# The first head loads between the stores of Q and of K in the projection of an attention layer

## The edit

In the turn of the third chunk (`n == 2`), the wait for the stores of the first two chunks and the 13 loads of the first heads are issued behind the two stores of Q and ahead of the wait for K's parts and the two stores of K, where they were issued behind all four stores. Nothing else is changed.

```diff
                 for q in range(2):
                     sp.wait_ge(part_low, done(n) * 2 - 1 + q)
                     store_parts(n, q, parts[u][q], parts_stored[u])
-                if n == 2:
-                    all_stored(1)
-                    load_heads(sp, groups[0], parts_dram, v_dram, 0, 0, first_loaded, slice(0, 2), slice(0, 2))
+                    if n == 2 and q == 0:
+                        all_stored(1)
+                        load_heads(sp, groups[0], parts_dram, v_dram, 0, 0, first_loaded, slice(0, 2), slice(0, 2))
                 if n == 3:
                     all_stored(2)
                     load_heads(sp, groups[0], parts_dram, v_dram, 0, 0, second_loaded, slice(2, 3), None)
```

## What the kernel has to compute

```python
# x: (4, 2048, 256), H = 16 heads of HD = 16
def attn(x):
    q, k, v = (split_heads(x @ W.T) for W in (Wq, Wk, Wv))
    q, k = rope(q), rope(k)
    scores = einsum('bhqd,bhkd->bhqk', q, k) / HD + causal_mask
    out = einsum('bhqk,bhkd->bhqd', softmax(scores), v)
    return merge_heads(out) @ Wo.T + bo

def ffn(x):                       # 8 experts of 128, the best 2 of each token
    logits = einsum('bsd,ed->bse', normed(x), normed(centroids)) + einsum('bsd,ed->bse', x, w_route)
    gates = top2_softmax(logits)
    h = gelu(einsum('bsd,edh->bseh', x, w1) + b1)
    return einsum('bse,bsed->bsd', gates, einsum('bseh,ehd->bsed', h, w2) + b2)

x = x + attn(layernorm(x))
x = x + ffn(layernorm(x))
```

## Baseline

| | before |
|---|---|
| device time, median of 3 (lowest to highest) | 1644.94 us (1644.3 to 1644.98) |
| time of the profiled execution | 1644.18 us |
| its span in the profile | 1642.4 us |
| TensorE busy | 1585.9 us (97%) |
| ScalarE busy | 1309.0 us (80%) |
| GpSimd busy | 799.1 us (49%) |
| VectorE busy | 760.9 us (46%) |
| DMA over the span | 101 GB/s |

### Its profile

How to read it: one execution, slowest core, us unless ns; L and a number is a source line. 1 busy time by engine, 2 the same in 40 slices (tenths; PEclk the granted TensorE clock), 3 DMA queues, 4 the chain that set the end, 5 groups by cost and what they waited for, 6 DMA issues and landing times. The chain is left out here.

```text
span 1642.4 us, 32034 instructions
## 1 busy us (share of the span) xinstructions
PE 1585.9 (97%) x11815; PEld 856.4 (52%) x11815; DVE 760.9 (46%) x1788; ACT 1309.0 (80%) x1543; POOL 799.1 (49%) x644
## 2 busy tenths in 40 slices
PE   6899999999999999999999999999999999999998
PEld 5543433343333333333433333333588888888887
DVE  7532432334233333333211313133388787887887
ACT  6589999899898999989899999998755555465563
POOL 4653545446445464444542432435455655555552
PEclk9899999999999999999999999999999999999999
DMA  6996574746647366572847726610111212112100
GB/s 234 295 198 169 116 126 130 138 98 113 131 139 136 88 122 124 144 112 91 135 101 165 110 37 136 90 33 8 58 40 46 69 38 75 40 38 77 38 24 31
DMA packets 82749, 167.97 MB, mean 102 GB/s; under 512 B 10588, under 2 KB 39428, under 8 KB 74948
## 3 DMA queue, kind: packets, MB, share of 16 engines
q1 hardware_dynamic: 82628, 166.35, 45.1%
HBM read 99.20 MB, written 67.11 MB: 101 GB/s over the span
## 5 line engine op out<-in xcount | busy, mean ns | idle before, releaser
L921 ACT ACTIVATE b_probs<-bank 128x1024 f32<-128x1024 f32 x1088 | 1009.2, 1116 | 87.5 <-PE bank L744 85.0
L1001 POOL TENSOR_TENSOR b_probs<-b_probs,b_tri 128x512 f32<-128x512 f32 (+1 forms) x320 | 340.6, 1079 | 560.3 <-ACT b_probs L921 560.2
L764 PE MATMUL bank<-b_probs,b_v 128*32 128x512 f32 (+3 forms) x5120 | 582.8, 541 | 14.3 <-POOL b_probs L1001 10.5
L744 PE MATMUL bank<-b_q,b_k 48*128 48x512 f32 (+3 forms) x2560 | 434.7, 420 | 11.0 <-DMA b_v<-v_dram 6.9
L744 PEld LDWEIGHTS bank<-b_q,b_k 48*128 48x128 f32 x2560 | 204.4, 185 | 401.6 <-ACT b_probs L921 246.4
L1894 POOL TENSOR_TENSOR c_hid<-c_hid,c_hid 128x512 fp32r<-128x512 f32 x128 | 165.4, 1293 | 184.0 <-ACT c_hid L1858 183.4
L1855 ACT ACTIVATE c_hid<-bank,c_b 128x512 f32<-128x512 f32 x128 | 88.3, 690 | 187.8 <-PE bank L1740 184.9
L1936 DVE SCALAR_TENSOR_TENSOR c_acc<-bank,c_gates,c_acc 128x256 f32<-128x256 f32 x448 | 191.7, 474 | 68.4 <-PE bank L1773 68.0
L764 PEld LDWEIGHTS bank<-b_probs,b_v 128*32 128x32 f32 x5120 | 110.7, 108 | 203.7 <-issue 149.6
L1251 DVE STREAM_TRANSPOSE b_o<-bank 128x512 f32<-128x512 f32 x64 | 45.9, 717 | 353.5 <-PE bank L764 353.5
L1773 PE MATMUL bank<-c_w,c_hid 128*128 128x256 f32 x1536 | 209.5, 285 | 0.1
(11 more groups left out here) (140 smaller groups left out, 1153.1 us busy)
## 6 DMA issues: line engine op xcount, KB each, us to landing
parts_dram<-a_parts SPq DMA_DIRECT2D x64, 512.0 KB, 7.9
b_q<-parts_dram SPq DMA_DIRECT2D x90, 256.0 KB, 8.6
b_k<-parts_dram SPq DMA_DIRECT2D x90, 256.0 KB, 18.8
v_dram<-a_v SPq DMA_DIRECT2D x16, 1024.0 KB, 5.0
b_v<-v_dram SPq DMA_DIRECT2D x15, 1024.0 KB, 24.8
a_x<-x SPq DMA_DIRECT2D x16, 512.0 KB, 3.9
att_dram<-b_on SPq DMA_DIRECT2D x256, 32.0 KB, 1.7
c_att_sb<-att_dram SPq DMA_DIRECT2D x16, 512.0 KB, 4.5
```

The lines of the kernel that those rows point to most:

```text
L744: mm = pe.matmul(scores_slot(m)[:, side, part.columns], k_sb[g % 2][of, pair, part.keys], q_sb[g % 2][of, pair, part.tokens], start=True, ...
L764: mm = pe.matmul(bank[2 * HD * j:2 * HD * (j + 1), 6 + half[chunk], part.queries], v_heads[g % 2][:, part.kb, j, :], probs[(2 * n + j // 2 ...
L921: nc.scalar.activation(probs[m % PB][:], scores_slot(m), ACT.Exp, scale=1.0 / HD).then_inc(probs_ready, 1)
L1001: nc.gpsimd.tensor_tensor(of, of, tri_sb[:].unsqueeze(2).to_broadcast([P, 2, len(steps[n].masked), P]), ALU.mult).then_inc(probs_masked, 1)
```

## Measured

The kernel needs nearly the same time, 0.37% more.

| | before | after |
|---|---|---|
| device time, median of 20 | 1644.96 us | 1651.61 us |
| lowest to highest | 1641.0 to 1650.56 us | 1647.31 to 1654.39 us |
| ratio to before, 95% interval | | 1.0037 (1.0028 to 1.0046) |
| time of the profiled execution | 1644.18 us | 1647.31 us |
| its span | 1642.4 us | 1645.5 us |

A forecast was written before the change was run, and what follows sets the result against it. The prediction took the fifth chunk's Q cast, waiting for the K stores, to delay the first exponential by 6 us, with TensorE 97% busy afterwards: 1644.9 + 6 = 1651 us, range 1646.5 to 1653.5 us.

The forecast's parts named there:

- the other side: At SyncE's K stores: not queued behind the loads and landed by 61 us, the cast stays, loads give 1 us, 1644 us.
- The 6 us are carried to the end: From the attention's first exponential, near 76 us instead of 70.03 us, the delay of 6 us lasts to the kernel's end.

## Afterwards

### Why the prediction was right

The main cause of the measured outcome, +6.65 us (1644.96 to 1651.61 us, where 1651 us was predicted): the third chunk's two K stores now stand behind 13 loads in SyncE's order. The fifth chunk's Q cast on ScalarE, which writes the high part of Q into the staging buffers of the third chunk, waits for them because the stores of Q and of K are counted on one semaphore; it runs at 67.60 us where it ran at 60.54 us. With the cast every step up to the first exponential of the attention is late, which came 5.97 us later. Three runs show it. With Q and K counted apart and the changed order kept, the cast was back in place and the ratio to the kernel before fell from 1.0037 to 1.0010. With the cast alone made late, in the kernel before and with no transfer moved, the kernel took 1650.99 us, a ratio of 1.0049. With the K stores issued on ScalarE's queue, 6.7 us earlier, the cast ran 6.8 us earlier and the kernel took 1643.71 us, a ratio of 0.9999.

Point by point:

- The loads were to start near 50 us and to land near 66 us. They started at 49.87 us and the scores began at 64.97 us. Right.
- The earlier loads were to be worth 1 us at most, since ScalarE wasn't ready for the first exponential much before the scores came. Right: with the K stores on ScalarE's queue the loads landed 1.2 us earlier than before, the first exponential came 0.7 us earlier and the time did not change.
- The K stores were to be issued near 58.3 us and to land between 66 and 69 us, the cast to run near 67.5 us and the first exponential near 76 us. Measured: issued at 58.26 us, landed by 67.5 us, the cast at 67.60 us, the exponential at 76.00 us. Right.
- It was to end on the other side, at 1644 us, if the K stores didn't queue behind the loads. They do in one queue. On ScalarE's queue they didn't, and the kernel took 1643.71 us, that of the kernel before (1643.8 us).
- "The 6 us are carried to the end, because TensorE is 97% busy afterwards" held in size, but is the weak step: it left TensorE's clock out. The 5.97 us at the first exponential were 4.83 us at an instruction at 1112 us that both programs have, because TensorE ran 2.6 us less at half rate behind the later start. In the profiled executions of six variants this distance, too, went with the half rate behind the first exponential: with 50 extra matrix products ahead of the first scores, whose results nothing reads, it lasted 9.8 us, as before (10.0 us), and 7.2 of 7.3 us were still there; with 59 products there was none, and 3.9 of 6.6 us were. Near 1150 us the clock then took 1.5 us from the distance in the changed kernel's trace, and added 1.4 us in that of the kernel whose cast alone was late; in the other five variants, where it was that of the kernel before, the distance stayed within 0.1 us. So the profiled execution ends only 3.1 us later than that of before, the median of twenty 6.65 us later. That 6 us came so near to 6.65 us is in part luck: the clock took 1.1 us, and by difference some 1.8 us were added in the median behind 1112 us, which no trace of the changed kernel shows.

The Trainium skill, "TensorE: Matmul & The Clock Gate", section "Terms", puts the penalty of throttled time at that time multiplied by (1 - K/N), which is half of it at half rate. The traces agree roughly where TensorE set the pace: 2.6 us less of it gave 1.1 us, and 3.6 us less near 1150 us gave 1.5 us, where an estimate by that rule is 1.3 and 1.8 us. They don't where it waited for ScalarE: with 59 extra products the whole 10.0 us went and gave 2.7 us.

The Trainium skill, "DMA: Bandwidth & Descriptors", section "Issuing engines are not separate DMA queues", says that transfers started by several engines run on the same 16 engines and that this saves only the issuing engine's time, "which is usually small relative to the DMA itself". The first part fits the run with the K stores on ScalarE's queue, where the cast moved by 6.8 us and the issue by 6.7 us. The second fits transfer by transfer: in the kernel before a load of Q or K took 0.42 to 1.25 us to issue and 4.0 to 7.1 us to land. It misleads for 13 in a row: their issue alone took 8.3 us of SyncE's time, more than either K store needed to land (6.2 and 7.7 us).

What stays open: no trace of the changed kernel with a mean clock of 0.990 to 0.992 was taken, so that the 3 to 4 us by which 15 of its 20 executions are longer than the other five (0.994) are put down to the stretch near 1150 us only by likeness. There the kernel whose cast alone was made late had 6.8 us at half rate, in an execution with a mean clock of 0.991. In every profiled execution TensorE stands for 2.0 us in that stretch; why the clock falls behind it in some and not in others was not tried. With Q and K counted apart and the changed order, 2.3 us were left, a ratio of 1.0010 (1.0000 to 1.0020). 1.1 us of them lie outside the span, as in the kernel before with the same split. The rest is unexplained: the K cast waits there for its own stores, 1.4 us longer than in the kernel before with the split, but the first exponential came no later for it (23.3 us behind the third chunk's V store, for 23.6 us).

### What to carry to other kernels

Before a transfer is moved ahead in a queue, list who waits for the ones that it passes: here the last load landed 4.2 us earlier for a consumer that wasn't ready, and the stores behind them held up a reuse of their buffer on another engine by 7.1 us. A semaphore that counts several transfers passes on the delay of the latest to users of all; counting Q and K apart, or issuing the passed stores from an engine with spare time, took all or most of the loss away. Follow both chains to the first instruction that needs them together; here that was the first exponential, and it told the sign and nearly the size.

### What the runs showed of the hardware

Issuing is a cost of its own in a busy queue: 13 loads kept SyncE for 8.3 us, the six of Q at 0.85 us on average (5.08 us), the six of K at 0.46 us (2.75 us). With two stores of 512 KB on ScalarE's queue at the same time, the same six loads of Q took SyncE 8.18 us to issue.

TensorE's half rate at the start was worth less than half of its length, since at full rate TensorE waited for ScalarE instead. With 59 extra products ahead of the first scores the clock never fell below full rate from 66 to 90 us, where the kernel before had a mean of 0.72; 10.0 us less at half rate gave 2.7 us in the trace, and by its five executions the kernel was still 0.40% slower than the kernel before.

TensorE's clock moved the time at a place far from the edit: near 1150 us the profiled executions of the kernel before, of the changed kernel and of the kernel before with the Q cast alone made late had 3.6, 0 and 6.8 us at half rate (granted clock 0.91, 1.00 and 0.83 from 1145 to 1165 us). A single profile of a kernel can therefore miss half of a loss of 0.4%: 3.1 us in the span against 6.65 us in the medians.
